# A new order of one group's work in the slice stage, with totals on ScalarE and the biases taken out of the matmuls

### What does this kernel compute?

```
def _L2_ffn_ref(x, W_fx, b_fx, W_x, b_x, W_slice, b_slice, temperature, hy_in_w, hy_conv_w, hy_conv_b, hy_dt_bias, hy_A_log, hy_D, hy_fcD_w, hy_norm_w, hy_out_w, out_w, out_b):
    H, P, G, NS, K = (8, 64, 64, 64, 3)
    D_INNER = H * P
    def _hydra(u, in_w, conv_w, conv_b, dt_bias, A_log, Dp, fcD_w, norm_w, out_w):
        zxbcdt = u @ in_w.T
        z = zxbcdt[..., :D_INNER]
        xBC = zxbcdt[..., D_INNER:D_INNER + CONV_DIM]
        dt = zxbcdt[..., -2 * H:]
        dt = jax.nn.softplus(dt + dt_bias)
        xBC = sum((xp[:, k:k + L, :] * conv_w[:, k] for k in range(K))) + conv_b
        xBC = jax.nn.silu(xBC)
...
        dA = jnp.exp(dt * -jnp.exp(A_log))
        dBx = jnp.einsum('blh,bln,blhp->blhpn', dt, B2, x2)
        def step(h, inp):
            dA_t, dBx_t, C_t = inp
            h = h * dA_t[:, :, None, None] + dBx_t
            return (h, jnp.einsum('bhpn,bn->bhp', h, C_t))
...
        y = y + x_og * jnp.repeat(x_og @ fcD_w.T + Dp, P, axis=-1)
        yg = y * jax.nn.silu(z)
        yg = yg * jax.lax.rsqrt(jnp.mean(jnp.square(yg), -1, keepdims=True) + 1e-05) * norm_w
        return yg @ out_w.T
    fx = (x @ W_fx.T + b_fx).reshape(B, N, H, P).transpose(0, 2, 1, 3)
    xm = (x @ W_x.T + b_x).reshape(B, N, H, P).transpose(0, 2, 1, 3)
    sw = jax.nn.softmax((xm @ W_slice.T + b_slice) / temp, axis=-1)
    snorm = sw.sum(2)
    st = jnp.einsum('bhnc,bhng->bhgc', fx, sw) / (snorm + 1e-05)[..., None]
    st = st.transpose(0, 2, 1, 3).reshape(B, G, D_INNER)
...
    out = jnp.einsum('bhgc,bhng->bhnc', ot, sw).transpose(0, 2, 1, 3).reshape(B, N, D_INNER)
    return out @ out_w.T + out_b

```

### Which lines change?

For each group, TensorE now begins with the step sizes (`steps`), then the first four blocks of the convolution's inputs, the states' blocks later, and the matmuls of the gate z after the states' transposes, in banks 2 and 3. `pool_tokens` falls into two pieces: `turn_weights` (transposes and fx) and the rest. The totals of the weights are no longer matmuls with a column of ones: ScalarE copies the turned weights in four pieces with an accumulated sum each. ScalarE copies fx, without its bias; VectorE adds -1e-5 times the bias to the raw slices, multiplies by the inverse totals and adds the bias. The output's bias is added to x by GpSimd and not by a matmul. Half of the copies into `otb` go to ScalarE, and `seg_rhs`, `gu`, `gd`, `m1` and `m2` get a buffer for each pair. The softmax's sums and products of group g + 2 are made at the end of g, where before they stood at the beginning of g + 1.

```diff
+        bfx, bfx_low = sb("bfx", [P, CK]), sb("bfx_low", [P, CK])
...
+        ob_all = sb("ob_all", [P, P])
...
+                def copy_weights(g, u, b):
+
                     act.wait_ge(ap.sem, ap.done(g, f"swT{b}"))
-                    if b == 0 and before is not None:
-                        act.wait_ge(bv.sem, bv.all_done(before))
-                    aa.mark(act.activation(swT[u][:, b, :, :], bank[4][:].rearrange("p (k n) -> p k n", k=CK), ACT.Copy),
-                            f"swT{b}")
...
+                    for k in range(CK):
+                        last = act.activation(swT[u][:, b, k, :], bank[4][:, k * P:(k + 1) * P], ACT.Copy, accum_out=tot[:, k:k + 1])
+                    aa.mark(last, f"swT{b}")
+                    act.wait_ge(ap.sem, ap.done(g, f"fx{b}"))
+                    aa.mark(act.activation(fx[:], bank[5][:], ACT.Copy), f"fx{b}")
 
...
                 with act.Fori(0, c.turns) as i:
                     for u in range(2):
                         g = i * 2 + u
-                        convolve(g)
-                        copy_weights(g + 1, 1 - u, 0, g)
+                        n, v = g + 1, 1 - u
+                        steps(g)
+                        convolve(g, 0, 4, lambda j: bank[2 + j // 2], "xbc", "xa")
+                        copy_weights(n, v, 0)
+                        convolve(g, 4, 6, lambda j: bank[0], "bc45", "xa45")
                         silu(g)
-                        steps(g)
-                        copy_weights(g + 1, 1 - u, 1)
-                        model(g)
-                        copy_weights(g + 1, 1 - u, 2)
-                        copy_weights(g + 1, 1 - u, 3)
+                        decays(g, 0)
+                        copy_weights(n, v, 1)
+                        decays(g, 1)
+                        copy_states(g)
+                        copy_weights(n, v, 2)
+                        gates(g)
+                        copy_weights(n, v, 3)
+                        squares(g, 0)
                         turn(g + 2)
-                        squares(g)
+                        squares(g, 1)
                         turn_y(g)
-                        spread(g)
-                        soften(g + 2)
+                        for b in range(3):
+                            soften(g + 2, b)
+                        turned(g)
+                        for b in range(3):
+                            spread(g, b)
+                        soften(g + 2, 3)
+                        spread(g, 3)
...
                     for q in range(PAIRS):
-                        pool.wait_ge(bv.sem, bv.done(g, "da"))
-                        if q:
-                            pool.wait_ge(bp.sem, bp.done(g, f"seg{q - 1}"))
-                        bg.mark(pool.tensor_tensor(seg_rhs[0][:], over_t(dn[:, q, 0, :]), over_h(up[:]), ALU.mult), f"seg{q}f")
+                        bg.mark(pool.tensor_tensor(seg_rhs[q][0][:], over_t(dn[:, q, 0, :]), over_h(up[:]), ALU.mult), f"seg{q}f")
+                    bg.mark(pool.tensor_tensor(xg[:, g, :, :], xg[:, g, :, :], ob_all[:].unsqueeze(1).to_broadcast([P, GB, P]), ALU.add), "bias")
...
-                def lift(g, b):
-                    dve.wait_ge(ap.sem, ap.done(g, f"fx{b}"))
-                    av.mark(dve.tensor_tensor(fx[b % 2][:], bank[5][:], bfx[:], ALU.add), f"fx{b}")
-
-                def totals(g, b):
-                    dve.wait_ge(ap.sem, ap.done(g, f"total{b}"))
-                    av.mark(dve.tensor_scalar(rs[:], bank[6][:, 0:CK], 1e-5, None, ALU.add), f"norm{b}")
+                def inverses(g, b):
+                    dve.wait_ge(aa.sem, aa.done(g, f"swT{b}"))
+                    av.mark(dve.tensor_scalar(rs[:], tot[:], 1e-5, None, ALU.add), f"norm{b}")
                     own(av, g, f"norm{b}")
                     av.mark(dve.reciprocal(rs[:], rs[:]), f"rnorm{b}")
                     own(av, g, f"rnorm{b}")
@@ -2567,45 +2562,24 @@
                                               rs[:].unsqueeze(2).to_broadcast([P, CK, SP]), ALU.mult), f"inv{b}")
 
                 def slices_of(g, u, b):
...
                     dve.wait_ge(ap.sem, ap.done(g, f"inv{b}"))
+                    to = st[u][:, :, b, :]
                     for r in range(2):
                         half = slice(SP * r, SP * r + SP)
-                        dve.tensor_copy(st[u][half, :, b, :], bank[7][half, :].rearrange("p (k r g) -> p k r g", k=CK, r=2)[:, :, r, :])
-                    dve.drain()
-                    av.mark(dve.tensor_tensor(st[u][:, :, b, :], st[u][:, :, b, :],
-                                              bank[6][:, CK * SP:2 * CK * SP].rearrange("p (k g) -> p k g", k=CK), ALU.mult), f"st{b}")
...
-
+                        last = dve.tensor_tensor(st[u][half, :, b, :], bank[7][half, :].rearrange("p (k r g) -> p k r g", k=CK, r=2)[:, :, r, :],
+                                                 bfx_low[half, :].unsqueeze(2).to_broadcast([SP, CK, SP]), ALU.add)
+                    av.mark(last, f"raw{b}")
+                    own(av, g, f"raw{b}")
+                    av.mark(dve.tensor_tensor(to, to, bank[6][:, 0:CK * SP].rearrange("p (k g) -> p k g", k=CK), ALU.mult), f"mul{b}")
+                    own(av, g, f"mul{b}")
+                    av.mark(dve.tensor_tensor(to, to, bfx[:].unsqueeze(2).to_broadcast([P, CK, SP]), ALU.add), f"st{b}")
...
+                def gates(g, q):
+                    dve.wait_ge(ba.sem, ba.done(g, f"z{q}"))
+                    bv.mark(dve.tensor_tensor(zs[q][:], zs[q][:], bank[2 + q][:], ALU.mult), f"zs{q}")
+
...
                 def turned(g):
                     dve.wait_ge(bp.sem, bp.done(g, "ot"))
-                    for j in range(0, CK, 2):
-                        for r in range(2):
-                            half = slice(SP * r, SP * r + SP)
-                            last = dve.tensor_copy(otb[half, j:j + 2, :, half],
-                                                   bank[j // 2][half, :].rearrange("p (j b t) -> p j b t", j=2, b=GB))
+                    for r in range(2):
+                        half = slice(SP * r, SP * r + SP)
+                        last = dve.tensor_copy(otb[half, 0:2, :, half], bank[0][half, :].rearrange("p (j b t) -> p j b t", j=2, b=GB))
                     bv.mark(last, "ot")
 
                 def finish(g):
+                    dve.wait_ge(bg.sem, bg.done(g, "bias"))
...
                 with dve.Fori(0, c.turns) as i:
                     for u in range(2):
                         g = i * 2 + u
-                        n = g + 1
+                        n, v = g + 1, 1 - u
+                        steps(g)
                         normalise(g + 2, n)
-                        gates(g)
-                        soften(n)
+                        more_steps(g)
                         convolve(g)
-                        lift(n, 0)
-                        totals(n, 0)
+                        inverses(n, 0)
+                        convolve_states(g)
+                        slices_of(n, v, 0)
                         silu(g)
-                        steps(g)
-                        slices_of(n, 1 - u, 0)
-                        lift(n, 1)
-                        totals(n, 1)
-                        backward(g, 1)
-                        slices_of(n, 1 - u, 1)
-                        lift(n, 2)
-                        totals(n, 2)
-                        slices_of(n, 1 - u, 2)
+                        inverses(n, 1)
                         products_of_states(g)
-                        model(g, 0)
-                        lift(n, 3)
-                        totals(n, 3)
-                        model(g, 1)
-                        slices_of(n, 1 - u, 3)
-                        gate(g)
+                        model(g)
+                        slices_of(n, v, 1)
+                        inverses(n, 2)
+                        gates(g, 0)
+                        slices_of(n, v, 2)
+                        gates(g, 1)
+                        inverses(n, 3)
+                        for q in range(PAIRS):
+                            gate(g, q)
                         scale(g)
-                        logits(g + 2, range(2))
+                        slices_of(n, v, 3)
+                        for b in range(3):
...
+                    ap.mark(pe.matmul(bank[4 + b][:], xT[:, b * P:(b + 1) * P], wc[:].rearrange("p h g -> p (h g)"),
+                                      start=True, stop=True), f"logit{b}")
+
+                def turn_weights(g, b):
+                    pe.wait_ge(ag.sem, ag.done(g, f"sw{b}"))
+                    if b == 0:
+                        pe.wait_ge(av.sem, av.done(g, f"logit{GB - 1}"))
+                    else:
+                        pe.wait_ge(aa.sem, aa.done(g, f"fx{b - 1}"))
                     flat = sw[b][:].rearrange("p h g -> p (h g)")
-                    pe.wait_ge(ag.sem, ag.done(g, f"sw{b}"))
-                    if b:
-                        pe.wait_ge(aa.sem, aa.done(g, f"swT{b - 1}"))
```

(196 more changed lines are left out.)

228 lines of the change are left out of this document (94 added, 134 removed).

### Where does the old version spend its time?

How to read it: one execution, slowest core, us unless ns; L and a number is a source line. 1 busy time by engine, 2 the same in 40 slices (tenths; PEclk the granted TensorE clock), 3 DMA queues, 4 the chain that set the end, 5 groups by cost and what they waited for, 6 DMA issues and landing times. The chain is left out here.

```text
span 4007.9 us, 49902 instructions
## 1 busy us (share of the span) xinstructions
PE 3085.2 (77%) x14500; PEld 2354.9 (59%) x14500; DVE 2525.4 (63%) x7152; ACT 1713.0 (43%) x3200; POOL 1197.7 (30%) x1153
## 2 busy tenths in 40 slices
PE   4765748888866995578888888888888866639997
PEld 4654636665655874456666666666666643327885
DVE  5875756677655877755555545555555557747888
ACT  3553526666645871122222222222222234428885
POOL 0464750113134770011112111122111103441772
PEclk8657977888878996778888888888888877759998
DMA  4215632311005762200000000000000023113774
GB/s 126 71 48 162 203 88 84 101 35 45 18 25 172 246 204 84 75 18 1 1 0 0 0 0 0 0 0 0 0 0 0 0 69 110 41 40 113 246 241 145
DMA packets 215614, 281.94 MB, mean 70 GB/s; under 512 B 64301, under 2 KB 143555, under 8 KB 215388
## 3 DMA queue, kind: packets, MB, share of 16 engines
q1 hardware_dynamic: 188124, 223.18, 18.5%
q0 software_dynamic: 27264, 56.28, 4.0%
HBM read 195.77 MB, written 83.58 MB: 70 GB/s over the span
## 5 line engine op out<-in xcount | busy, mean ns | idle before, releaser
L1088 POOL DMA_INDIRECT rows_y<-e_yrow,e_dest x468 | 513.2, 1097 | 368.6 <-DVE e_yrow L1239 203.2
L512 POOL DMA_INDIRECT rows_x<-e_rows,e_idx_a x192 | 189.0, 984 | 858.4 <-DVEq L503 806.6
L1129 ACT ACTIVATE e_g_full<-e_hid,e_bias_t 128x512 f32<-128x512 f32 x390 | 268.9, 689 | 159.3 <-PE e_hid L1304 145.3
L1227 DVE TENSOR_TENSOR e_g_lo<-e_g_full,e_g_hi 128x512 fp32r<-128x512 f32 x454 | 294.0, 688 | 5.8 <-ACT e_g_hi L1134 1.6
L1134 ACT ACTIVATE e_g_hi<-e_g_full 128x512 fp32r<-128x512 f32 x340 | 215.0, 632 | 29.9 <-PE e_ysum L1304 7.8
L2491 POOL TENSOR_TENSOR sl_sw<-sl_sw,sl_mx 128x512 f32<-128x512 f32 x72 | 72.8, 1042 | 506.9 <-DVE sl_mx L2547 506.9
L512 POOL DMA_INDIRECT rows_x<-e_rows,e_idx_b x192 | 191.0, 995 | 58.5 <-issue 57.6
L1302 PE MATMUL e_hid<-e_x_hi,e_w1t 128*128 128x512 f32 x390 | 176.1, 452 | 3.1 <-DVE e_x_lo L1217 2.0
L2811 PE MATMUL sl_bank<-sl_st,sl_in_t 128*128 128x256 f32 x768 | 172.3, 381 | 0.0
L1478 ACT ACTIVATE ha_sc<-ha_sc,ha_mx 128x128 f32<-128x128 f32 x512 | 156.4, 394 | 21.9 <-DVE ha_mx L1588 21.8
L2788 PEld LDWEIGHTS sl_bank<-ones,sl_sw 128*128 128x128 f32 x544 | 97.8, 258 | 110.5 <-DVE sl_st L2575 77.6
(11 more groups left out here) (548 smaller groups left out, 8138.6 us busy)
## 6 DMA issues: line engine op xcount, KB each, us to landing
e_w1t<-e_scr SPq DMA_DIRECT2D x78, 512.0 KB, 5.3
e_w2t<-e_scr SPq DMA_DIRECT2D x78, 512.0 KB, 3.7
e_xrow<-rows_x SPq DMA_DIRECT2D x117, 260.0 KB, 3.8
e_scr<-e_cut SPq DMA_DIRECT2D x32, 512.0 KB, 3.0
e_w1t<-e_scr SPq DMA_DIRECT2D x39, 256.0 KB, 3.6
e_w2t<-e_scr SPq DMA_DIRECT2D x39, 256.0 KB, 2.9
ha_fetched<-rows_y SPq DMA_DIRECT2D x16, 512.0 KB
mm_fetched<-rows_y SPq DMA_DIRECT2D x16, 512.0 KB
```

What stands on the lines that cost most here:

```text
L512: pool.indirect_dma_start(c.rows_x[:], bass.IndirectOffsetOnAxis(ap=idx[:, n:n + 1], axis=0), self.xn[:, r % RROWS * GB + b, :], None, bou ...
L1088: pool.indirect_dma_start(rows_y[:], bass.IndirectOffsetOnAxis(ap=dest[:, j % DRING, k:k + 1], axis=0), yrow[j % 2][:, k, :], None, bounds ...
L1129: act.activation(g_full[k][:], hid[k][:], ACT.Gelu, bias=biases(i)[:, j:j + 1]).then_inc(gelu_done, 1)
L1227: dve.tensor_tensor(g_lo[k][:], g_full[k][:], g_hi[k][:].bitcast(F32), ALU.subtract).then_inc(lo_done[k], 1)
```

### How fast was the old version?

| | before |
|---|---|
| time, median of 3 | 4015.81 us |
| profiled execution's own time | 4010.03 us |
| its span in the trace | 4007.9 us |
| TensorE busy | 3085.2 us (77%) |
| VectorE busy | 2525.4 us (63%) |
| ScalarE busy | 1713.0 us (43%) |
| GpSimd busy | 1197.7 us (30%) |
| mean granted TensorE clock | 0.824 of full speed |

### Faster or slower?

The edit saved 9.6% of the run time.

After the change the kernel takes 3631.26 us (median of 4 runs, 3629.8 to 3638.81) against 4014.98 us before (median of 4 runs, 4013.74 to 4018.75). The ratio is 0.9044, 95% interval 0.9027 to 0.9062: 384 us or 9.6% faster.

What follows compares the result with a forecast made beforehand. TensorE was taken to bound the kernel in the slice stage. Removed work 7.3, waits and clock together 4 and 1, made 12.3 us a group, 197 us over 16 groups: 4015.8 to 3819 us, 8 times in 10 between 3740 and 3900.

Steps and rivals of the forecast that it cites:

- TensorE bounds the stage: Slice stage: TensorE sets the period, working about 78 of a group's 92.2 us; 12.3 us saved over 16 groups, 197 us.
- The clock: TensorE in the slice stage: a clock that falls less often after shorter waits, counted as 1 us a group only.
- The waits: TensorE's waits for sl_st, sl_fx and sl_seg_rhs, about 7.3 us a group, filled with other work; 3 us given back.
- The wait of the third batch behind VectorE's model: Third batch's pooling waits until VectorE, after both pairs' model, has read the second batch's slices; 3 us given back.
- The removed work: Matmuls taken off TensorE: 5.4 us a group for the totals and 1.9 for bias rows, together 7.3 us.
- ScalarE has room for the totals and fx: Four-piece weight copies with sums, and fx copies, add a few microseconds on ScalarE, which is three quarters idle.
- The way to a slower kernel: VectorE's later slice work and four-piece copies make TensorE wait every batch: 4 to 5 us more a group, 4090 us; slower 0.09.

Runs made afterwards that it cites:

- the offloading alone: The kernel before, old order, with totals summed and fx copied by ScalarE, biases by algebra, the output's bias on GpSimd: 3907.46 us, ratio 0.9727.

### Why was the prediction right in direction and too small?

The main cause of the measured gain, 384 us, is the new order of TensorE's work and of the pieces on the other engines that feed it, with the buffers that go with it. It took most of the waits out of TensorE's program, 14.4 us a group before and 6.1 after, and with them most of the time at the lower clock. With the order kept and the removed matmuls put back as work, the kernel still took 3666.5 us, 347 us less than before; with the offloading alone in the old order it took 3907.5 us, 106 us less. With the offloading in the old order and a granted clock of 0.99 besides, got by filling TensorE's waits with matmuls whose results are dropped, it took 3849.0 us, 81.7 us a group. So 13.5 of the 24.0 us a group come neither from the removed work nor from the clock alone: the old order keeps TensorE 20.5 us a group in waits there, filled or not, the new one 6.1.

How the waits divide between the order itself and what came with it is not shown. In the kernel before, GpSimd stood for 109.7 us over 15 groups until TensorE had read the one buffer of seg_rhs, the inputs of the decays:

```profile
L2503 POOL TENSOR_TENSOR sl_seg_rhs<-sl_dn,sl_up 128x512 f32<-128x512 f32 x30 | 46.4, 1546 | 276.5 <-DVE sl_dn L2636 166.8 <-PE sl_bank L2832 109.7
```

TensorE's own wait for it, 1.8 us a group, ended in a kernel that has both a second buffer and other work between the two uses. The wait for otb, from which the results are spread over the tokens, fell from 2.0 to 0.7 us a group where ScalarE makes half of it. No run had the order without these.

The prediction was 3819 us from three terms, 7.3 us a group for removed work, 4 for waits and 1 for the clock, 12.3 together. The mechanisms were right and all three sizes were off, by far the most that of the clock.

- **TensorE bounds the stage, and the gain is 16 times that of one group.** Right: the group went from 92.2 to 68.2 us, and 16 x 24.0 us is 384.
- **The clock, counted as 1 us "for a clock that falls less often".** This is the step that failed. The old kernel's own work took 77.8 us of TensorE a group; with its waits filled by dropped matmuls, at a granted clock of 1.00, it took 66.0. So 11.8 us a group were paid for running part of it at the lower level. The kernel after runs at 0.97 and pays about 0.9 of that still (62.1 us, where the work left after the offloading took 61.1 in the old order at 0.99), which leaves 10.8 us. The profile before gave the most that could be had: a mean of 0.87 with only two levels means that about a quarter of the 92.2 us ran at half speed, and there eight matmuls took 2.06 us instead of 1.16, so by this estimate up to about 12 us of TensorE's time were the clock's.
- **The waits, counted as 4 us.** They gave 8.2 us (214.8 us of waits over 15 groups before, 91.9 after). The prediction looked at three waits, for the slices, fx and seg_rhs, 7.3 us a group, and gave 3 of them back. Those three with their successors did come to 2.6 us less. It left out that the change also ended the waits for mb (what weighs the model's inputs), the turned weights and yT (the model's result, turned to be projected back) and shortened that for y, and it named the one for otb without a figure; these five gave 5.6 us a group.
- **The wait of the third batch behind VectorE's model.** Right, and of the size named: 3 us a group were given back for it, and the wait for the slices of the second batch is 44.0 us over 15 groups, 2.9 us.
- **The removed work, counted as 7.3 us.** Too large: 66.0 - 61.1 = 4.9 us near the full clock. The 7.3 us were read from matmuls of which many ran at the lower level: those for the totals, 5.4 us of it, took 3.9 us a group (58.5 us over 15) in the old order with its waits filled, and those for the bias 1.9 us as before. What makes the remaining 0.9 us was not taken apart. Put back into the new order, the work cost even less, 2.6 us a group, since part of it fell into idle time.
- **ScalarE has room for the totals and fx.** Right: its busy time rose from 23.4 to 29.9 us a group, far below the 68.2.
- **The way to a slower kernel,** four new waits of 3 us beyond the old ones at the lower clock, did not come: one wait of that length is left, and the waits fell altogether.

The three terms as measured are 10.8 for the clock, 8.2 for the waits and 4.9 for the work, 23.9 us. They are an account of where TensorE's time went, not of what each would be worth alone. The clock alone, by filled waits in the old kernel, was worth 108 us or 6.8 us a group, since a faster TensorE in the old order waits longer (its fills and idle time make 19.3 us a group, where it was idle for 14.4); the offloading alone was worth 6.9 and both together 10.5, less than their sum. The fills themselves cost little there: behind six of the eight a wait of 0.2 to 1.7 us is left, so they ended before what TensorE waited for; behind those for seg_rhs and yT none is left, and how far these two ran past the wait was not measured.

### What carries over to other kernels?

Where an engine with two clock levels bounds a stage, read its mean clock before pricing its waits: busy time at 0.87 hid about 12 us a group here, and a matmul price taken from such a stage can be too high, as that of the totals was (5.4 us a group against 3.9). Here the gain came where waits of the bounding engine had ready work of another group in front of them, and five waits that were not priced gave 5.6 us a group, more than the 2.6 of the three that were; so count them all. Filling the waits with matmuls whose results are dropped is a cheap test of how much of a stage is clock and how much is latency.

### What did the runs show of the hardware?

VectorE and GpSimd delayed each other where both worked on operations with two inputs in SBUF, and which of them paid, and how much, was not the same in the two kernels. In the kernel before, VectorE's half of seg_rhs took 692 ns and GpSimd's, beside it, 1546; in the group from 2418 us on VectorE's begin 0.04 and 0.05 us ahead of GpSimd's. In the kernel after, where two follow each other on either engine, VectorE's half means 1299 ns (691 at the shortest) and GpSimd's 1399 (1042 at the shortest), and one operation of mb on 64 partitions went from 845 to 1034 ns. A timeline of the kernel after shows VectorE paying, just ahead of TensorE's longest wait:

```profile
2348.28 2.54 POOL L2509 TENSOR_TENSOR sl_m<-sl_dt,sl_gd 128x512 f32<-128x512 f32 x2 [11.22 <-DVE sl_gd L2649]
...
2348.60 1.32 DVE L2657 TENSOR_TENSOR sl_m<-sl_dt,sl_gu 128x512 f32<-128x512 f32 x1
...
2350.05 1.32 DVE L2660 TENSOR_TENSOR sl_m<-sl_m 128x512 f32<-128x512 f32 x1
...
2350.79 2.94 POOL L2513 TENSOR_TENSOR sl_y<-sl_xs,sl_fcd 128x512 f32<-128x512 f32 x2
...
2351.49 2.78 DVE L2665 TENSOR_TENSOR sl_mb<-sl_m,sl_dec 64x512 f32<-64x512 f32 x2
...
2354.30 0.69 DVE L2657 TENSOR_TENSOR sl_m<-sl_dt,sl_gu 128x512 f32<-128x512 f32 x1
2355.12 0.69 DVE L2660 TENSOR_TENSOR sl_m<-sl_m 128x512 f32<-128x512 f32 x1
2355.93 1.39 DVE L2665 TENSOR_TENSOR sl_mb<-sl_m,sl_dec 64x512 f32<-64x512 f32 x2
2357.35 0.86 DVE L2570 TENSOR_TENSOR sl_st<-sl_bank,sl_bfx_low 64x256 f32<-64x256 f32 x2
...
2358.27 2.08 PE L2784 MATMUL sl_bank<-sl_sw,sl_fx 128*128 128x128 f32 x8 [3.38 <-DVE sl_st L2570]
```

The first pair's three steps take 1.32, 1.32 and 2.78 us while GpSimd works, the second pair's the same three 0.69, 0.69 and 1.39 us once it is done. That is 2.65 us on VectorE ahead of the slices for which TensorE then waits 3.38 us. The Trainium skill, "SBUF — State Buffer", section "Who interferes with whom", says that a VectorE instruction with two SBUF inputs contends with a GpSimd instruction that reads SBUF; the trace agrees, 1.32 against 0.69 us. Whether the wait would shrink by as much without GpSimd's work there was not tried.
